# Ranks on GpSimd, earlier key pages, and the new values multiplied head by head

### Which function is being tuned?

```python
# layer 1: ranks of every token, mixed by its expert weights
p_mix = jnp.einsum('bte,er->btr', weights_full, LiMEs)        # 8 experts, 32 ranks
delta = jnp.einsum('btr,ro->bto', z * p_mix, Bmat) * scaling  # scaling 0.5
# layer 3: 32 query heads, 8 key heads, 512 cached keys in 16 pages, 32 new keys
k_all = jnp.concatenate([kc, k], axis=1)
v_all = jnp.concatenate([vc, v], axis=1)
scores = jnp.einsum('bqhd,bkhd->bhqk', q, k_all) * SCALE      # cached keys beyond the length are masked
probs = jax.nn.softmax(scores, axis=-1)
o = jnp.einsum('bhqk,bkhd->bqhd', probs, v_all)
```

### Which lines change?

In the routing stage GpSimd computes the mixed ranks of tiles 2 to 7 and VectorE only those of tiles 0 and 1; GpSimd adds the 8 experts in halves where VectorE used one reduction. In the attention stage ScalarE requests the last two key pages of batch 1 before its first unit. The new keys' weights are copied as they are (128x128) instead of being spread over 4 blocks; each head has its own matmul with 32 rows, in two pairs, ahead of and behind the cached values of one unit. Heads 0 and 2 go to the bank of the other values, heads 1 and 3 to another bank, from which ScalarE copies them out and VectorE adds them to the output.

```diff
             pool.tensor_scalar(amask[:], amask[:], k.c("adapter"), None, ALU.is_equal).then_inc(amask_ready, 1)
-            pool.wait_ge(w2_in, 32)
-            for t in range(TILES):
+            pool.wait_ge(amask_ready, 2)
+            link = Link(pool, rank_steps)
+            link(pool.tensor_scalar(z1h[:], k.z1[:], 0.5, None, ALU.mult))
+            pool.wait_ge(zs_ready, 2)
+            def ranks(a, b):
+                link(pool.tensor_tensor(mixed[:, a:b], pr[:, a:b].rearrange("p t (o e) -> p t o e", o=1).broadcast_to([P, b - a, R1, E1]),
+                                        bc(lime[:], 1, b - a), ALU.mult))
+                n = E1
+                while n > 2:
+                    n //= 2
+                    link(pool.tensor_tensor(mixed[:, a:b, :, 0:n], mixed[:, a:b, :, 0:n], mixed[:, a:b, :, n:2 * n], ALU.add))
+                link(pool.tensor_tensor(zp[:, a:b], mixed[:, a:b, :, 0], mixed[:, a:b, :, 1], ALU.add))
+                link(pool.tensor_tensor(zp[:, a:b], zp[:, a:b], z1h[:].rearrange("p (t r) -> p t r", r=R1)[:, a:b], ALU.mult))
+                link(pool.tensor_copy(zp3[:, a:b, 0:2, :], bc(zp[:, a:b], 2, 2)))
+                pool.tensor_tensor(zp3[:, a:b, 2, :], zp[:, a:b], zp3[:, a:b, 0, :].bitcast(F32), ALU.subtract).then_inc(ranks_ready, 1)
+            def offset(t):
...
+            ranks(2, 4)
+            pool.wait_ge(ranks_ready, 1)
+            pool.wait_ge(w2_in, 32)
+            for t in range(2):
+                offset(t)
+            pool.wait_ge(x2b_ready, 2)
+            ranks(4, 6)
+            pool.wait_ge(ranks_ready, 2)
+            ranks(6, TILES)
+            pool.wait_ge(ranks_ready, 3)
+            for t in range(TILES):
+                if t >= 2:
+                    offset(t)
                 split_first(pool, t // KC, t % KC)
...
             ranks(0, 2)
-            def fetch(t, s):
+            def fetch(t, s, ranked=0):
+                if ranked:
+                    dve.wait_ge(ranks_ready, ranked)
                 if not isinstance(t, int) or t >= 2:
...
                 fetch(s, s)
-            ranks(2, 4)
             for s in S2:
                 add_delta(0, s, True)
-            ranks(4, 6)
             dve.wait_ge(amask_ready, 2)
...
             for s in S2:
-                fetch(2 + s, s)
+                fetch(2 + s, s, 1)
             PER = 10
...
                     for s in S2:
-                        fetch(it * 2 + s + 4, s)
+                        fetch(it * 2 + s + 4, s, 2 if first else 3)
                     for s in S2:
...
                     add_base(it, s, first)
-                if first:
-                    ranks(6, TILES)
                 if not last:
...
     fresh = sb("fresh", [P, 2, HH, NS])
-    fT = sb("fT", [P, HH, P])
+    fT = sb("fT", [P, P])
+    heads_out = lambda b: k.qkT[:, bass.ds(b, 1), HH:, :].rearrange("p o (h two g) n -> p two (o h) (g n)", two=2, g=G)
     mask = sb("mask", [P, WIDE])
...
     ops = ctx.enter_context(nc.psum_tensor(f"ops{hh}", [P, 2, 512], F32))
-    mask_ready, vidx_ready, kq_ready, fT_done, fT_kept, fresh_done = (
-        n(x) for x in ("mask_ready", "vidx_ready", "kq_ready", "fT_done", "fT_kept", "fresh_done"))
+    mask_ready, vidx_ready, kq_ready, fT_done, fT_kept = (
+        n(x) for x in ("mask_ready", "vidx_ready", "kq_ready", "fT_done", "fT_kept"))
+    even_done, odd_done, odd_kept = n("even_done"), n("odd_done"), n("odd_kept")
     blank_done = n("blank_done")
...
                 if not isinstance(b, int) or b > 0:
-                    pe.wait_ge(fT_kept, b)
+                    pe.wait_ge(odd_kept, b)
                 pe.transpose(tps[:, 1, 0:P], fresh[:, s].rearrange("p h t -> p (h t)"), k.c("ident")).then_inc(fT_done, 1)
...
-            def values_fresh(i, s):
-                pe.wait_ge(vn_in[s], i * 16 + 16)
-                pe.wait_ge(fT_kept, i * 2 + s + 1)
-                pe.matmul(ops[:, s, :], vn[:, s, :], fT[:].rearrange("p h q -> p (h q)"), start=False, stop=True)\
-                    .then_inc(fresh_done, 1)
+            def values_fresh(i, s, pair):
+                if pair == 0:
+                    pe.wait_ge(vn_in[s], i * 16 + 16)
+                    pe.wait_ge(fT_kept, i * 2 + s + 1)
+                else:
+                    pe.wait_ge(even_done, (i * 2 + s) * 2 + 1)
+                    pe.wait_ge(odd_done, (i * 2 + s) * 2 + 1)
+                for h in (2 * pair, 2 * pair + 1):
+                    rows = slice(h * NS, (h + 1) * NS)
+                    if h % 2 == 0:
+                        pe.matmul(ops[:, s, h * P:(h + 1) * P], vn[rows, s, :], fT[rows, :], start=False, stop=(pair == 1))\
+                            .then_inc(even_done, 1)
+                    else:
+                        pe.matmul(tps[:, 1, (pair + 1) * P:(pair + 2) * P], vn[rows, s, :], fT[rows, :], start=(pair == 0), stop=(pair == 1))\
+                            .then_inc(odd_done, 1)
...
                         turn_fresh(j * 2 + 1 - m // HH, 1 - m // HH)
+                    if m % HH == 3 and not (first and m < HH):
+                        values_fresh(j, 1 - m // HH, 0)
                     if not (first and m < 3):
                         values(i if m >= 3 else i - 1, (m - 3) % NU, u - 3)
-                    if m % HH == 2 and not (first and m < HH):
-                        values_fresh(j, 1 - m // HH)
+                    if m % HH == 3 and not (first and m < HH):
+                        values_fresh(j, 1 - m // HH, 1)
             keep_going(k, pe, tps[:, 0, :], 3)
...
             values(NB // 2 - 1, NU - 1, U - 1)
-            values_fresh(NB // 2 - 1, 1)
+            for pair in range(2):
+                values_fresh(NB // 2 - 1, 1, pair)
...
                 if not first:
-                    act.wait_ge(fresh_done, b - 1)
+                    act.wait_ge(even_done, b * 2 - 2)
+                    act.wait_ge(odd_done, b * 2 - 2)
                 act.dma_start(vn[:, s, :], vnew[bass.ds(b * HH * NS, HH * NS), :]).then_inc(vn_in[s], 16)
             def body(i, first, last):
+                if first:
+                    for j in range(2):
+                        late_page(NPP - 2 + j, 1, 1)
                 for m in range(NU):
...
                                    accum_out=rs[:, us:us + 1]).then_inc(exp_done, 1)
-                    if m % HH in (0, 2) and not (last and s == 1):
+                    if m % HH in (0, 2) and not (last and s == 1) and not (first and s == 0):
                         late_page(NPP - 2 + m % HH // 2, b + 1, 1 - s)
                         new_values(b, s, first)
+                    if m % HH == 3 and not (first and s == 0):
+                        odd_heads(b - 1)
+            def odd_heads(b):
+                act.wait_ge(odd_done, b * 2 + 2)
+                act.copy(heads_out(b)[:, 1], tps[:, 1, P:3 * P].rearrange("p (h q) -> p h q", q=P)).then_inc(odd_kept, 1)
             body(0, True, False)
...
             keep(NU - 1, NB * HH - 1)
+            odd_heads(NB - 1)
...
                     u, b = i * NU + m, i * 2 + s
-                    if h == 3 and not (last and s == 1):
+                    if h == 2 and not (last and s == 1):
                         fetch(b + 1, 1 - s)
...
                     j = i if m >= HH else i - 1
-                    if m % HH == 1 and not (first and m < HH):
+                    if m % HH == 2 and not (first and m < HH):
                         keep_fresh(j * 2 + 1 - m // HH)
...
                 if not isinstance(b, int) or b > 0:
-                    dve.wait_ge(fresh_done, b)
-                dve.tensor_tensor(fT[:], bc(tps[:, 1, 0:P], 1, HH), bc(k.c("block4"), 2, P), ALU.mult).then_inc(fT_kept, 1)
+                    dve.wait_ge(even_done, b * 2)
+                    dve.wait_ge(odd_done, b * 2)
+                dve.tensor_copy(fT[:], tps[:, 1, 0:P]).then_inc(fT_kept, 1)
...
-                dve.wait_ge(fresh_done, b + 1)
-                dve.tensor_copy(k.qkT[:, bass.ds(b, 1), HH:, :].rearrange("p o g n -> p (o g n)"), ops[:, s, :]).then_inc(o_kept, 1)
+                dve.wait_ge(even_done, b * 2 + 2)
+                dve.wait_ge(odd_kept, b + 1)
+                held = ops[:, s, :].rearrange("p (h two q) -> p two h q", two=2, q=P)
+                dve.tensor_copy(heads_out(b)[:, 0], held[:, 0])
+                dve.tensor_tensor(heads_out(b)[:, 1], held[:, 1], heads_out(b)[:, 1], ALU.add).then_inc(o_kept, 1)
             body(0, True, False)
```

More of the change, by code:

```diff
@@ L870, in route_phase @@
     zp = sb("zp", [P, TILES, R1])
+    z1h = sb("z1h", [P, TILES * R1])
     zp3 = sb("zp3", [P, TILES + 2, 3, R1], F32R)
@@ L905, in route_phase @@
     x3res = dram["x3res"].rearrange("(t p) d -> t p d", p=P)
-    bparts_ready = k.sem("bparts_ready")
+    bparts_ready, rank_steps, ranks_ready = (k.sem(n) for n in ("bparts_ready", "rank_steps", "ranks_ready"))
     passed = k.sem("passed_route")
```

### What does the profiler show before the change?

The page is one execution under the profiler, slowest core; times in us unless marked ns, Lnnn a source line. Parts: engine busy times, 40 slices in busy tenths (PEclk is TensorE's granted clock), DMA queues, the critical chain, the costliest instruction groups (busy, mean ns, idle before and its releaser), DMA issues. The chain is left out here.

```text
span 1502.4 us, 30827 instructions
## 1 busy us (share of the span) xinstructions
PE 1423.8 (95%) x8079; PEld 1180.0 (79%) x8079; DVE 996.1 (66%) x2584; ACT 642.2 (43%) x1827; POOL 681.6 (45%) x804
## 2 busy tenths in 40 slices
PE   2898879999899999999999999899999999999998
PEld 2887448888688888888787888688888888787887
DVE  8665842786577877787642677577788777545543
ACT  1021124675455555555221666455555555323211
POOL 5051431666566666665500566656666666200300
PEclk9999889999999999999999999999999999999999
DMA  5720225101577777775314110267777777311101
GB/s 165 271 117 1 92 69 148 36 28 28 151 210 220 226 213 212 217 223 161 105 49 123 54 49 25 74 203 212 215 221 218 215 214 219 128 49 60 64 28 43
DMA packets 198219, 201.16 MB, mean 134 GB/s; under 512 B 26547, under 2 KB 158675, under 8 KB 197012
## 3 DMA queue, kind: packets, MB, share of 16 engines
q1 hardware_dynamic: 145684, 110.42, 24.3%
q0 software_dynamic: 25408, 77.75, 17.0%
q10 hardware_dynamic: 27072, 12.33, 2.9%
HBM read 189.84 MB, written 10.57 MB: 133 GB/s over the span
## 5 line engine op out<-in xcount | busy, mean ns | idle before, releaser
L1583 POOL DMA_INDIRECT vb<-in_vrows,vidx x256 | 246.9, 964 | 169.5 <-PE ops L1642 108.1
L1751 DVE CUSTOM_DVE_ANT_0 smin<-sps,mask 128x576 f32<-128x576 f32 x256 | 193.9, 758 | 130.9 <-PE sps L1614 127.0
L1642 PE MATMUL ops<-pT,vb 128*128 128x128 f32 x2048 | 272.3, 276 | 2.2 <-DMA vb<-in_vrows,vidx 2.2
L1685 ACT COPY pT<-tps 128x512 f32<-128x512 f32 x256 | 149.8, 585 | 289.0 <-PE tps L1624 288.8
L1468 POOL TENSOR_TENSOR qc<-qc,qs 128x256 f32<-128x256 f32 x160 | 158.4, 1009 | 225.2 <-DVE qs L1448 225.1
L1642 PEld LDWEIGHTS ops<-pT,vb 128*128 128x128 f32 x2048 | 250.8, 193 | 2.5 <-DMA vb<-in_vrows,vidx 2.5
L1708 ACT ACTIVATE pm<-smin,low 128x544 f32<-128x544 f32 x256 | 191.9, 750 | 9.7 <-DVE low L1751 8.6
L1612 PE MATMUL sps<-kq 128*128 128x288 f32 x512 | 168.0, 410 | 3.6 <-DMA kq<-in_kpages 3.4
L1330 PE MATMUL pq<-wh,x3h 128*128 128x512 f32 x384 | 158.6, 413 | 4.1 <-PEq L153 4.1
L1624 PE MATMUL tps<-cst,pm 128*128 128x128 f32 x1024 | 154.9, 274 | 2.0 <-DVE pm L1771 2.0
L1614 PE MATMUL sps<-kq 128*128 128x256 f32 x512 | 153.2, 381 | 0.0
(11 more groups left out here) (366 smaller groups left out, 2630.6 us busy)
## 6 DMA issues: line engine op xcount, KB each, us to landing
kq<-in_kpages SPq DMA_DIRECT2D x772, 64.0 KB
kq<-in_wqkv SPq DMA_DIRECT2D x48, 256.0 KB, 2.6
toep<-scratch_kpad SPq DMA_DIRECT2D x16, 512.0 KB, 5.1
kq<-in_kpages ACTq DMA_DIRECT2D x124, 64.0 KB
worw<-in_wo SPq DMA_DIRECT2D x28, 256.0 KB, 2.7
rtab<-scratch_ropetab SPq DMA_DIRECT2D x2, 2048.0 KB, 11.2
scratch_vnew<-qc SPq DMA_DIRECT2D x64, 64.0 KB, 1.8
vb<-in_vrows,vidx POOLq DMA_INDIRECT x256
```

Source lines behind the costliest of these rows:

```text
L1583: pool.indirect_dma_start(vb[:, s, c, :], None, vrows, bass.IndirectOffsetOnAxis(vidx[:, s, c:c + 1], 0)).then_inc(v_in[s], 16)
L1642: last = pe.matmul(ops[:, s, h * P:(h + 1) * P], vb[:, s, c, h * HD:(h + 1) * HD], pT[:, us, c * P:(c + 1) * P], start=(h == 0 and c == 0) ...
L1685: act.copy(pT[:, us, :], tps[:, 0, :]).then_inc(pT_kept, 1)
L1751: dve.tensor_tensor_reduce(out=sm[:, us, :].rearrange("p (j n) -> p j n", j=2), in0=sps[:, us, :, 0:CA], in1=mask[:].rearrange("p (j n) -> ...
```

### How fast was the old version?

| what | us |
|---|---|
| time, median of 3 runs (lowest, highest) | 1503.37 (1500.13, 1503.97) |
| profiled execution: its time | 1504.45 |
| profiled execution: its span | 1502.4 |
| TensorE matmuls busy in the span | 1423.8 (95%) |
| VectorE, ScalarE, GpSimd busy | 996.1, 642.2, 681.6 |
| stretch 500.71 to 660.07 (attention): TensorE, VectorE, ScalarE, GpSimd busy | 159.36, 127.14, 88.38, 99.16 |
| stretch 396.60 to 398.60: granted clock of TensorE | 0.61 |
| stretch 398.60 to 400.60: granted clock of TensorE | 0.54 |
| stretch 400.70 to 410.70: granted clock of TensorE | 1.00 |
| one unit of TensorE elsewhere, 508.42 to 510.67 | 2.25 |
| first wait of the second attention stage for key pages | 1.0 |
| in the routing stage, VectorE's `bxm` at 170.60 ends TensorE's idle time of | 2.62 |

### What was expected?

TensorE was taken to set the pace in the attention stages; 13 us from paired matmuls, 4 from earlier key pages and 4 from moved ranks made 21 off 1503.4, about 1483 us, range 1466 to 1502.

### What happened to the run time?

Slower: a run takes 1.6% more time than it did.

| kernel | median us (lowest, highest) | ratio to before (95% interval) |
|---|---|---|
| before | 1503.36 (1500.13, 1505.82), 6 runs | |
| changed | 1525.86 (1521.45, 1530.39), 6 runs | 1.0155 (1.0136, 1.0175) |

The change costs 22.5 us. The span of the profiled execution is 1524.1 us; its own time is 1525.95.

What follows compares the result with a forecast made beforehand.

Steps and rivals of the forecast that it cites:

- TensorE sets the pace in the attention stages: Attention stages: TensorE busy all the time from 500.71 to 660.07 us, while the other engines have room.
- only one part of each head would run beside the other: New values' matmuls: a pair costs 0.33 us, both pairs 0.67; 0.20 us saved, 64 times, 13 us.
- The 27 us of saving that the forecast held possible: New values' matmuls: the saving if the pairs ran wholly side by side; not the 13 us counted.
- a change between 128 and 32 rows costs nothing in the sum: Attention batches: the sum of 21 us saved holds no cost for changes between 128 and 32 rows.
- the forecast's account of how the kernel could get slower: Array drains at four changes per batch, 0.1 us each: 26 us, no overlap, 1521 us; chance of slower 0.10.
- the added copies on VectorE and ScalarE cost nothing: Attention stages: VectorE's short copy and split output and ScalarE's copy count nothing, as neither engine is near its limit.
- earlier key pages give back 4 us: Starts of attention stages: earlier requests give back most of 2.4 us wait and lower clock in first, about 1 in second.
- a wait of 1.0 us: Start of the second attention stage: earlier requests should give back about 1 us there, of 4 us in all.
- the ranks on GpSimd give back 4 us: Routing stage: ranks hold VectorE at 165.43 to 170.60 and 179.46 while GpSimd idles; moved, 2 us back each time.
- The last two parts together: Ranks on GpSimd and earlier key pages: 4 us each, 8 gained outside the new values' multiplication.

### Why was the prediction wrong: the passages between all rows and part of them?

The change replaced one matmul of 512 columns per batch by four of 32 rows and 128 columns in two pairs, moved the ranks to GpSimd and requested two key pages earlier. The kernel went from 1503.4 to 1525.9 us; 1483 had been forecast.

**The main cause.** TensorE must pass from 128 rows to 32 and back around each pair, four times per batch, and each passage costs 0.20 us. It has two halves of about 0.1 us, both read from the starts in the trace: the first load of weights after a passage doesn't start under the matmul in front, but about 0.1 us after the point where the next matmul would have begun, and that matmul then takes 0.1 us longer, as its load starts together with it. (No run tests the two halves apart.) Per batch this makes 0.43 us of columns plus 0.80 us of passages, 1.23 in place of 0.87; the period of a batch rises from 9.96 to 10.34 us, and 64 batches make 24 us (an estimate from the two periods). Four other kernels show that it is the passages. With one matmul of all rows put back and the rest of the change kept, the kernel took 1498.6 us. With four matmuls in the same places but all 128 rows, it took 1505.1, with a period of 10.00 to 10.03. With every pair run twice, so that the columns doubled and the passages stayed four, the period grew by 0.44 us, against the 0.43 of the added columns alone. With two matmuls of 64 rows, thus two passages per batch instead of four and the same columns side by side, it took 1497.4, and the period was 9.93 us.

The profiled executions before and after differ by 21.7 us, and the stages add up to it. From the first transpose of new keys' weights to the output stage, the two attention stages grew by 11.3 us (312.83 to 324.15) and 11.5 (312.53 to 324.03). From there to the next attention stage, or to the end, it takes 2.0 and 1.4 us more. The starts of the two attention stages gained 0.9 and 3.7 us, and up to the first of them the two executions are level within 0.1.

The Trainium skill states in "TensorEngine Tiling (Array Packing)", Key Properties, that changing the tiling mode, not just the tile, drains TensorE. The trace agrees: after the last part of every pair and before its first there is 0.1 us as of such a drain, and within the pair there is none.

**Step by step.**

- That TensorE sets the pace in the attention stages was right. From 500.86 to 656.00 us it has no idle time in the changed kernel either, and so every 0.1 us per batch came out as 6.4 us.
- That only one part of each head would run beside the other, so that a pair costs 0.33 us, was mis-sized, on the cautious side. Both heads run wholly side by side, 0.11 us per part of both and 0.21 per pair. When each pair was run twice, the kernel took 28.6 us more, against 27 for full sharing and 55 for none. The 27 us of saving that the forecast held possible were really there.
- That a change between 128 and 32 rows costs nothing in the sum: this is the step that failed. The cost stood only in the forecast's account of how the kernel could get slower, at 0.1 us each, 26 us in all and 1521 us, with a chance of 0.10 for a slower kernel. The mechanism named there was right, and the measured cost is twice that, 0.20 us. That its 1521 us lie near the 1525.9 measured is luck: its two errors, a cost half the true one and no sharing, cancel (0.87 + 0.4 against 0.43 + 0.8).
- That the added copies on VectorE and ScalarE cost nothing was nearly right. The kernel with all rows in four matmuls, which has them, has a period 0.04 to 0.07 us longer.
- Not foreseen: the end of each attention stage. From the last scores to the output stage's first matmul it takes 10.14 us (715.22 to 725.36) instead of 8.85. Part of it is only moved: the new values of the last batch but one, which lay ahead of these scores, now lie behind them. The last pair waits 0.18 us for the first; and TensorE idles 2.21 us at the barrier instead of 1.66, as a copy and a sum follow its last matmul. After the first stage the granted clock was 0.65 from 725.30 to 730.20, against 1.00 in the like stretch before. The same idle time after the second stage brought no fall of the clock, so the 0.65 isn't explained by its length alone.
- That earlier key pages give back 4 us, most of it in the first stage, came out near in the sum and wrong in its parts: 0.9 us in the first stage and 3.7 in the second. In the first, key pages were one of two things under way; the wait for them shrank from 2.39 to 1.23 us and 1.28 us of waiting for cached values came in. In the second, the forecast counted only a wait of 1.0 us and not the low clock behind it: the kernel before ran at a granted clock of 0.53 from 974.30 to 981.10 us, after 2.24 us of waiting for cached values and 0.97 for keys; the changed kernel waited 1.10 and 0.75 us, and its clock stayed at 1.00. How much of this the requests did isn't shown: with the one matmul and the old places of its steps put back and the requests kept, the first stage's start gained 1.7 us and the second's only 0.55 (16.15 us from its first scores to the first transpose of new weights, against 16.70), and the clock was 0.50 there (971.00 to 974.00). No kernel had the early requests alone.
- That the ranks on GpSimd give back 4 us, 2 at each of two places, failed in its first step, that GpSimd idles there. In the kernel before it works from 165.07 to 171.83 and from 178.83 to 185.60 us, on the addition for `x2b` and on splitting weights, and idles 7 us ahead of each. In the changed kernel the first gates' router came 2.8 us earlier, but the projection stage only 1.6. In the other kernels with the same routing code it came 1.6 and twice 2.5 us earlier, and once, with the 64-row matmuls, 1.4 later, each time counted from the routing stage's first transpose of ranks. Another 2.1 us came at the end of the projection stage, in code that is the same: there the kernel before had a granted clock of 0.66 (382.50 to 387.50), the one with the one matmul 1.00 (380.86 to 385.86).
- What the ranks' move lost on the way lies at VectorE's gates of tiles 2 and 3, where two operations of 16 elements took 1.13 and 1.10 us instead of 0.17. They ended within 0.03 us of two operations of GpSimd, a postponed splitting of a weight and the addition for `x2b`. "GPSIMD Engine Reference" of the Trainium skill, Specifications, says that GpSimd's SBUF interfaces are shared with VectorE, with contention for VectorE's instructions in a 2-port mode or with two SBUF inputs. Both slow operations have two inputs in SBUF, and the trace agrees with the page; that no other cause lengthened them was not tested. The kernel before had the like in the ranks themselves: beside GpSimd's work two steps of theirs on VectorE took 1.14 and 1.19 us (from 167.65 and 168.82), where they took 0.23 each a tile pair earlier, while GpSimd idled.

The last two parts together gave 2.7 us by the medians (1498.6 against 1501.3 in the same group of runs, ratio 0.9983), not 8. The profiled executions of these two kernels differ by 5.7 us; the one of the kernel before took 1504.45 us, over its medians of 1503.4 and 1501.3, so gains read from its trace, those at the lower clock above all, are on the high side. In the profiled execution of the changed kernel the routing stage also starts 3.7 us later than before, in code that is the same; the other four kernels with the same code start it within 0.8 us of before. It is not known why.

### What carries over to other kernels?

Matmuls on different parts of the rows did run side by side in full here, but only inside their group: count the passages between full and part rows first, at 0.2 us each here, and put all the part-row work of a step into one place, with enough columns to repay two passages. Two matmuls of 64 rows and 256 columns in one place took the loss of 22 us away, even though half of the products are with zeros. They gained next to nothing over one matmul of all rows: the period was 9.93 us against 9.96, and the kernels' times, 1497.4 and 1498.6 us (ratios 0.9977 and 0.9983), can't be told apart. A gain that is to come from moving work to an idle engine must be checked first for whether the engine idles at that very place, and then for what it does later, beside the engine that was relieved.

### What did the runs show of the hardware?

- Two float32 matmuls on different 32-row groups and different banks start 0.01 us apart and take 0.11 us per part of both (128 columns); for two on 64 rows with 256 columns it is 0.22 us (an estimate: 0.32 us from the first part to the second, 515.09 to 515.41, less 0.1 for the load that isn't hidden).
- A passage costs 0.20 us with 32 rows and with 64 rows alike: about 0.80 us for four in the changed kernel (1.23 less 0.43 of columns), 0.40 for two with the 64-row matmuls (period 9.93 in place of 10.34, with the same columns).
- With all 128 rows a load of weights does run under a matmul on the same rows (in the kernel before, load at 504.31, its matmul at 504.42, with the transposes' matmuls in front of it). "TensorE: Matmul & The Clock Gate" of the Trainium skill, The mechanism, says in one place that loads overlap with matmuls in flight only when the row group differs, and in another that they are also pulled ahead when they go to the background weight buffer. The trace doesn't fit the first taken alone and fits the two together. What isn't loaded ahead here is the first weight after a change in the number of rows (loads at 509.27 and 509.69 in the changed kernel, each together with its matmul).
